# Expert routing of a decoder layer: one-hot products in float32r with the weight in two parts, smaller links of the routing chain, and part of VectorE's subtractions moved to GpSimd

### Which function is being tuned?

```python
# H = 256, I = 512, 8 experts, top 2; xf: 4096 tokens x 256
xn = (xf - mu) * rsqrt(var + LN_EPS) * ln_scale + ln_bias
probs = softmax(xn @ gate_w.T)
tk_probs, tk_idx = top_k(probs, 2)
tk_probs = tk_probs / (sum(tk_probs, -1, keepdims=True) + EPS)
w = sum(tk_probs[..., None] * onehot(tk_idx), axis=1)
out = swiglu(xf, sWg, sWu, sWd)                      # shared expert
for e in range(8):
    out = out + w[:, e:e+1] * swiglu(xf, Wg[e], Wu[e], Wd[e])
# swiglu(x, wg, wu, wd) = silu(x @ wg) * (x @ wu) @ wd
```

### What was edited?

- The one-hot tables become float32r. The weight column is replaced by a high and a low part, so a one-hot product has 3 x 72 = 216 columns where it had 2 x 71 = 142, and GpSimd makes three scaled tables per step where it made two.
- The routing chain is cut into ten pieces at steps 0 to 9 (before: twelve at steps 0 to 7), with the piece that finds each tile's expert at step 17. Counting moves from step 3 to 4, the one-hot tables from steps 7 to 14 to steps 9 to 16, what follows them from step 16 to 18.
- GpSimd makes the low part of the tokens (`m_xT`) for early tiles 0 to 8 and 18 to 23, which VectorE made. For experts 0 to 2 ScalarE makes the high and GpSimd the low parts of the gate and up weights at steps 2 to 7, one matrix a step; ScalarE and VectorE split the other ten matrices at steps 18 to 22. To have those experts' weights in time, the queue of their loads waits for each before the next.
- `hot_row` lies in the place of the last experts' split weights.

```diff
-COUNT_AT = 3
-HOT_AT = 7
+COUNT_AT = 4
+HOT_AT = 9
 HOT = 4
 NHOT = NT // HOT
 COLS = HOT * TOP
-SPLIT_FROM = HOT_AT + NHOT + 1
-PIECES = [1, 1, 2, 1, 2, 2, 2, 1]
+VALUES = 3
+NTV = NTM + NTM % 2
+EXPERT_AT = HOT_AT + NHOT
+LEARN_AT = EXPERT_AT + 1
+SPLITS = [(x, m) for x in range(NE) for m in range(2)]
+POOL_EXPERTS = 3
+POOL_SPLITS = 2 * POOL_EXPERTS
+POOL_FROM = 2
+
+
+def splits_at(s):
+
+
+    if POOL_FROM <= s < POOL_FROM + POOL_SPLITS:
+        return [s - POOL_FROM]
+    first = POOL_SPLITS + 2 * (s - LEARN_AT)
+    return [k for k in (first, first + 1) if s >= LEARN_AT and k < len(SPLITS)]
+
+
+def low_on_pool(i):
+
+    return i < HOT_AT or LEARN_AT <= i < EARLY_TILES
+
+
+POOL_LOWS = sum(low_on_pool(i) for i in range(EARLY_TILES))
+
+
+def lows_on_pool(i):
+
+
+    return sum(low_on_pool(s) for s in range(i + 1)) + sum(k < POOL_SPLITS for s in range(i) for k in splits_at(s))
...
-        hot_row = table("r_hot_row", [P, 2, COLS, P])
-        hot_tile = table("r_hot_tile", [P, 2, COLS, 2, NTM])
+        weight_high = table("r_weight_high", [P, NT, TOP], F32R)
+        weight_low = table("r_weight_low", [P, NT, TOP])
+        hot_tile = table("r_hot_tile", [P, 2, COLS, VALUES, NTV], F32R)
+        hot_row_at = T["place"]["X"] + 4 * KD * FI * (NE - 2)
+        hot_row = nc.alloc_sbuf_tensor_at("r_hot_row", [P, 2, COLS, P], F32R, offset=hot_row_at)
...
+        def wait_low(eng, i):
+
+
+            if isinstance(i, int) and i < EARLY_TILES:
+                if low_on_pool(i):
+                    eng.wait_ge(lows_pool, lows_on_pool(i))
+                else:
+                    eng.wait_ge(t_in, sum(not low_on_pool(n) for n in range(i + 1)))
+            else:
+                eng.wait_ge(t_in, at(i, 1, 1 - POOL_LOWS))
...
+                    if 0 < s <= POOL_EXPERTS:
+
+                        sp.wait_ge(w_in, 32 * s)
                     for name in ("Wg", "Wu"):
                         sp.dma_start(T[name.upper()][:, s, :, :], T[name][s, :, :].rearrange("(k p) n -> p k n", p=P)).then_inc(w_in, 16)
-                if 0 <= s - SPLIT_FROM < NE:
-                    if s == SPLIT_FROM:
-                        sp.wait_ge(slots_done, 5)
-                    sp.dma_start(WD[:, s - SPLIT_FROM, :, :],
-                                 T["Wd"][s - SPLIT_FROM, :, :].rearrange("(k p) n -> p k n", p=P)).then_inc(wd_in, 16)
+                for x in (2 * (s - LEARN_AT), 2 * (s - LEARN_AT) + 1):
+                    if 0 <= x < NE:
+                        if x == 0:
+                            sp.wait_ge(slots_done, 6)
+                        sp.dma_start(WD[:, x, :, :], T["Wd"][x, :, :].rearrange("(k p) n -> p k n", p=P)).then_inc(wd_in, 16)
...
-            for q in range(NHOT):
+            def token_low(i):
+
+                e = i % 2
+                pool.wait_ge(t_high, i + 1)
+                pool.tensor_tensor(xT[1][:, e, :, :], turned_tile(i, e), xT[0][:, e, :, :], ALU.subtract).then_inc(lows_pool, 1)
+
+            def weight_part_low(k):
+                x, m = SPLITS[k]
+                w, high, low = SPLIT[m]
+                pool.wait_ge(w_high, k + 1)
+                pool.tensor_tensor(low[:, x, :, :], w[:, x, :, :], high[:, x, :, :], ALU.subtract).then_inc(lows_pool, 1)
+
+            def hot_values(q):
+
                 e = q % 2
+                one = hot_tile.bitcast(F32)[:, e, :, 0, :]
                 pool.wait_ge(hot_done, 2 * q + 2)
-                pool.tensor_tensor(hot_tile[:, e, :, 1, :], hot_tile[:, e, :, 0, :], columns(weight, q, NTM), ALU.mult).then_inc(tile_hot, 1)
-                pool.wait_ge(tile_hot, 2 * q + 1)
-                pool.tensor_tensor(hot_tile[:, e, :, 0, :], hot_tile[:, e, :, 0, :], columns(token, q, NTM), ALU.mult).then_inc(tile_hot, 1)
-            pool.wait_ge(slots_done, 5)
+                pool.tensor_tensor(hot_tile[:, e, :, 1, :], one, columns(weight_high.bitcast(F32), q, NTV), ALU.mult).then_inc(tile_hot, 1)
+                pool.tensor_tensor(hot_tile[:, e, :, 2, :], one, columns(weight_low, q, NTV), ALU.mult).then_inc(tile_hot, 1)
+                pool.wait_ge(tile_hot, VALUES * q + 2)
+                pool.tensor_tensor(hot_tile[:, e, :, 0, :], one, columns(token, q, NTV), ALU.mult).then_inc(tile_hot, 1)
+
+            for s in range(EARLY_TILES):
+                if low_on_pool(s):
+                    token_low(s)
+                for k in splits_at(s):
+                    if k < POOL_SPLITS:
+                        weight_part_low(k)
+                if 0 <= s - HOT_AT < NHOT:
+                    hot_values(s - HOT_AT)
+            pool.wait_ge(lows_pool, POOL_LOWS + POOL_SPLITS)
+            pool.wait_ge(slots_done, 6)
...
-                    pe.wait_ge(tile_hot, 2 * q + 2)
+                    pe.wait_ge(tile_hot, VALUES * q + VALUES)
                     for c in range(COLS):
                         mm = pe.matmul(inverse, hot_row[:, q % 2, c, :], hot_tile[:, q % 2, c, :, :].rearrange("p v n -> p (v n)"),
                                        start=(q == 0 and c == 0), stop=(q == NHOT - 1 and c == COLS - 1))
-                    mm.then_inc(inverted, 1)
+                    mm.then_inc(sums_done, 1)
...
+                    if c == 1:
+                        yield
...
+                link(dve.tensor_copy(weight_high[:, :, :], weight[:, :, :]))
+                link(dve.tensor_tensor(weight_low[:, :, :], weight[:, :, :], weight_high.bitcast(F32)[:, :, :], ALU.subtract))
                 yield
...
-                    if shift in (2, 8):
+                    if shift == 4:
...
-                yield
                 link(dve.tensor_tensor(slot[:, :, :], ps[:, 0, :, :], sums[:, a, :, :], ALU.add))
                 link(dve.tensor_tensor(slot[:, :, :], slot[:, :, :], over_t(tiles[:, :]), ALU.add))
+                yield
...
+                dve.tensor_tensor(slots[:, :], inverse[:, 2 * NTV:2 * NTV + NTM], slots[:, :], ALU.add).then_inc(slots_done, 1)
...
-                if t := tile(0):
+                if (t := tile(0)) and not (isinstance(t[0], int) and t[0] < EARLY_TILES and low_on_pool(t[0])):
...
-                for _ in range(PIECES[s] if s < len(PIECES) else 0):
+                if s <= HOT_AT or s == EXPERT_AT:
                     next(chain, None)
                 if 0 <= s - HOT_AT < NHOT:
                     one_hot(s - HOT_AT)
-                if s == SPLIT_FROM:
+                if s == LEARN_AT:
                     slots_learn()
-                x = s - SPLIT_FROM
-                if 0 <= x < NE:
-                    for m, (w, high, low) in enumerate(SPLIT):
-                        dve.wait_ge(w_high, 2 * x + m + 1)
+                for k in splits_at(s):
+                    if k >= POOL_SPLITS:
+                        x, m = SPLITS[k]
+                        w, high, low = SPLIT[m]
+                        dve.wait_ge(w_high, k + 1)
                         dve.tensor_tensor(low[:, x, :, :], w[:, x, :, :], high[:, x, :, :], ALU.subtract).then_inc(w_low, 1)
...
-                x = s - SPLIT_FROM
-                if 0 <= x < NE:
-                    if x == 0:
+                for k in splits_at(s):
+                    x, m = SPLITS[k]
+                    w, high, low = SPLIT[m]
+                    if x < POOL_EXPERTS and m == 0:
+                        act.wait_ge(w_in, 32 * (x + 1))
+                    if k == POOL_SPLITS:
                         act.wait_ge(w_in, 16 * 2 * NE)
-                    for w, high, low in SPLIT:
-                        act.activation(high[:, x, :, :], w[:, x, :, :], ACT.Copy).then_inc(w_high, 1)
+                        act.wait_ge(sums_done, 1 + NHOT)
+                    act.activation(high[:, x, :, :], w[:, x, :, :], ACT.Copy).then_inc(w_high, 1)
```

More of the change, by code:

```diff
@@ L1552, in phase_ffn @@
         token = table("r_token", [P, NT, TOP])
-        tile_no = table("r_tile_no", [P, NTM])
+        tile_no = table("r_tile_no", [P, NTV])
         row_no = table("r_row_no", [P, P])
@@ L1558, in phase_ffn @@
         expert = table("r_expert", [P, NTM])
-        hot_row = table("r_hot_row", [P, 2, COLS, P])
-        hot_tile = table("r_hot_tile", [P, 2, COLS, 2, NTM])
+        weight_high = table("r_weight_high", [P, NT, TOP], F32R)
[3 more added lines that the diff above has]
+        hot_row = nc.alloc_sbuf_tensor_at("r_hot_row", [P, 2, COLS, P], F32R, offset=hot_row_at)
+        assert 2 * COLS * P <= 2 * KD * FI
         assert place[0] <= T["place"]["WD"] + 4 * NE * KF * D
@@ L1563, in phase_ffn @@
         ps = psY[:, 1, :].rearrange("p (k t e) -> p k t e", k=2, e=NE)
-        inverse = psY[:, 1, 0:2 * NTM]
+        inverse = psY[:, 1, 0:VALUES * NTV]
         gathered = [sem("m_gathered_even"), sem("m_gathered_odd")]
-        t_done, t_high, t_in = sem("m_t_done"), sem("m_t_high"), sem("m_t_in")
+        t_done, t_high, t_in, lows_pool = sem("m_t_done"), sem("m_t_high"), sem("m_t_in"), sem("m_lows_pool")
```

(44 more changed lines are left out.)

### What does the profiler show before the change?

The page is one execution under the profiler, slowest core; times in us unless marked ns, Lnnn a source line. Parts: engine busy times, 40 slices in busy tenths (PEclk is TensorE's granted clock), DMA queues, the critical chain, the costliest instruction groups (busy, mean ns, idle before and its releaser), DMA issues. The chain is left out here.

```text
span 1745.3 us, 35512 instructions
## 1 busy us (share of the span) xinstructions
PE 1687.5 (97%) x11894; PEld 1099.2 (63%) x11895; DVE 1380.1 (79%) x2621; ACT 1099.0 (63%) x2272; POOL 358.0 (21%) x433
## 2 busy tenths in 40 slices
PE   7999999999999999999999999997899999999998
PEld 3443333333333333356689999986788888888887
DVE  6789999999999999734678999985757666666664
ACT  5338888888888888842577777773235545545552
POOL 2000000000000000031042222221120455555540
PEclk9759999999999999999999999998999999999999
DMA  6601211111111111144311221115525333333335
GB/s 217 189 15 26 43 31 33 32 30 30 30 30 30 30 30 30 36 140 134 117 49 43 104 99 50 43 53 177 170 73 161 48 53 51 53 54 51 51 57 166
DMA packets 93594, 124.80 MB, mean 72 GB/s; under 512 B 19307, under 2 KB 72863, under 8 KB 92863
## 3 DMA queue, kind: packets, MB, share of 16 engines
q1 hardware_dynamic: 75696, 99.34, 20.0%
q0 software_dynamic: 13728, 18.88, 6.8%
q10 hardware_dynamic: 4047, 4.91, 0.9%
HBM read 71.25 MB, written 46.60 MB: 68 GB/s over the span
## 5 line engine op out<-in xcount | busy, mean ns | idle before, releaser
L506 DVE TENSOR_REDUCE half_max<-psA 128x1 f32<-128x512 f32 x1024 | 633.6, 684 | 17.6 <-PE psA L559 16.3
L538 ACT ACTIVATE PT<-psB 128x1024 f32<-128x1024 f32 x512 | 518.5, 1025 | 129.5 <-PE psB L569 129.3
L559 PE MATMUL psA<-KS,QS 48*128 48x512 f32 x1024 | 401.4, 471 | 4.0 <-PEq L104 2.0
L569 PE MATMUL psB<-QS,KS 50*128 50x512 f32 x1024 | 369.4, 459 | 0.2 <-ACT PT L538 0.2
L588 PE MATMUL psO<-PT,VG 128*32 128x256 f32 x4096 | 331.2, 396 | 4.5 <-ACT OU L528 0.4
L559 PEld LDWEIGHTS psA<-KS,QS 48*128 48x128 f32 x1024 | 164.9, 193 | 225.0 <-DVE half_max L506 167.3
L588 PEld LDWEIGHTS psO<-PT,VG 128*32 128x32 f32 x4096 | 82.3, 108 | 194.5 <-issue 118.2
L1401 ACT ACTIVATE x_probs<-x_scores,x_neg_max 128x77 f32<-128x77 f32 x512 | 176.3, 358 | 6.4 <-DVE x_neg_max L1304 6.3
L1804 PE MATMUL m_psY<-swd_high,m_hT 128*128 128x256 f32 x760 | 158.9, 292 | 10.8 <-DVE m_hT L1939 10.7
L569 PEld LDWEIGHTS psB<-QS,KS 50*128 50x128 f32 x1024 | 147.0, 188 | 13.1 <-ACT PT L538 10.6
L1249 PE MATMUL psYx<-VO,x_ET 128*128 128x256 f32 x640 | 146.0, 383 | 1.0 <-ACT x_ET L1420 0.5
(11 more groups left out here) (228 smaller groups left out, 2685.8 us busy)
## 6 DMA issues: line engine op xcount, KB each, us to landing
QS<-q_parts SPq DMA_DIRECT2D x96, 128.0 KB
q_parts<-part SPq DMA_DIRECT2D x16, 512.0 KB, 4.3
OT<-OU SPq DMA_DIRECT2D x16, 512.0 KB, 3.7
mx_kept<-cx_mx SPq DMA_DIRECT2D x8, 616.0 KB, 5.5
cx_mx<-mx_kept SPq DMA_DIRECT2D x4, 1232.0 KB, 7.8
KS<-k_parts SPq DMA_DIRECT2D x32, 128.0 KB
xf_rows<-XF SPq DMA_DIRECT2D x32, 128.0 KB, 1.7
acc<-X SPq DMA_DIRECT2D x32, 128.0 KB, 1.8
```

The costliest lines, as they stand in the source:

```text
L506: dve.tensor_reduce(half_max[:, h * (TB // 2) + t % (TB // 2), n:n + 1], psA[:, bank_of(slot, 2 * v + r), :], axis=AX.X, op=ALU.max).then_ ...
L538: act.activation(PT[:, k % 4, 2 * a:2 * a + 2, :].rearrange("p h n -> p (h n)"), psB[:, u % 2, :, :].rearrange("p a n -> p (a n)"), ACT.Ex ...
L559: pe.matmul(psA[:, bank_of(slot, m), :], QS[top:top + KQ, slot, h // 2, t * P:(t + 1) * P], KS[top:top + KQ, slot, n * HALF:(n + 1) * HALF ...
L569: mm = pe.matmul(psB[:, u % 2, r, :], KS[top:top + KM, slot, c * P:(c + 1) * P], QS[top:top + KM, slot, a, half * HALF:(half + 1) * HALF], ...
```

### What were the times without the change?

| | us |
|---|---|
| median of 3 runs (range) | 1744.55 (1741.53 to 1755.4) |
| profiled execution, span | 1745.3 |
| TensorE busy | 1687.5 (97%) |
| VectorE busy | 1380.1 (79%) |
| ScalarE busy | 1099.0 (63%) |
| GpSimd busy | 358.0 (21%) |

### What happened to the run time?

About level: a run takes 0.47% less time than it did.

| | before | after |
|---|---|---|
| median, us | 1744.6 | 1737.4 (1731.2 to 1741.3) |
| ratio to before, 95% interval | | 0.9953 (0.9940 to 0.9966) |
| profiled span, us | 1745.3 | 1735.3 |
| last product of the stage before to first gate product, start to start, us | 2.73 | 4.60 |
| first gate product to first transpose of gathered tokens, us | 142.70 | 133.46 |

The medians differ by 7.2 us; by the ratio the changed kernel is about 8 us faster. The last product of the stage before this one starts at 1197.4 us of the span in one profile and at 1195.7 in the other; in kernels with the same code up to there it started anywhere from 1190.4 to 1199.6 us. So lengths are compared from that start: up to the first transpose of gathered tokens it is 145.43 us before and 138.06 after, 7.4 us less.

What follows compares the result with a forecast made beforehand. TensorE was taken to set the pace where the change acts. Gains of 5.5 (waits), 5.5 (one-hot products) and 1.5 (splitting) less 1.5 sum to 11 us, giving 1733.5; predicted 1734 us, 8 in 10 between 1727 and 1749.

Steps and rivals of the forecast that it cites:

- The products' rate: One-hot steps: eight float32r instructions of 216 columns at about 0.12 us each, about 0.95 us against 2.11, 1.0 us less a step.
- The strongest way to the other side: One-hot products: float32r below 256 columns four times slower per column, 10 us lost in place of 5.5 gained, 1749 us.
- GpSimd's third pass: One-hot steps: a third GpSimd pass of 1.14 us costs roughly 0.3 us a step, more in the first; products net 5.5 gained.
- Waits in the routing steps: TensorE's waits for `m_hT` and in counting, 10.5 us, about 8.5 in routing pieces: 3 us to stay, 5.5 gained.
- The start: Start of the stage: token subtraction 0 now stands behind GpSimd's constants, about 1 us lost.
- The half microsecond for the first gather: End of splitting: the first gather stands behind the last subtraction, 0.5 us lost.
- Splitting: Splitting steps of about 5.1 us, 2.1 us idle in 35: five instead of eight remain, 1.5 us gained.

### Why was the prediction right, and why its sum was too large?

The prediction was 1734 us, 11 us gained, within 1%. The kernel took 1737.4 us at the median, a ratio of 0.9953 (0.9940 to 0.9966), about 8 us; between the last product of the stage before and the first transpose of gathered tokens (the stretch in what follows) the profiles show 7.4 us less, 138.06 after 145.43. The direction and the places were right. Two terms were too large, because GpSimd's new work also holds up VectorE and closes a loop with it; splitting brought less and the start cost more than estimated as well.

**Main cause.** Of the 7.4 us, the one-hot products in float32r are the largest single part: with them put back in float32 and nothing else changed, this stretch was 4.4 us longer (a ratio of 0.9972 in place of 0.9953). Half of their work is gone (8 instructions in 0.96 us where 16 took 1.95, eight times). The other part is the shorter waits for `m_hT` in the routing steps, 3.85 us by the lengths of the steps, and 0.84 us from splitting in fewer steps; the start gave 1.4 us back. These parts come from the lengths of the steps; by them the one-hot steps give 4.1 us. The 4.4 of the kernel with float32 products is close to it: its steps were 6.59 us long where the kernel before had 6.56. All these shares are read from traces, whose equal steps repeat to a few hundredths of a microsecond; the measured times alone do not separate the two kernels.

**The products' rate: right.** The prediction took 0.12 us an instruction for 216 columns, as for 256, and 0.95 us for eight; measured 0.96 in steps that begin with a wait. The strongest way to the other side, float32r below 256 columns at four times the time per column (a factor that no row showed), did not happen: eight instructions took 0.89 us with 216 columns and 0.85 us with 144, where they did not wait.

**GpSimd's third pass: mis-sized.** The prediction counted 8.0 us saved by the products and 2.5 us lost to the third pass. With the weight's low column left out, and so two passes, the kernel took 1728.1 us (ratio 0.9918) and the stretch was 4.5 us shorter; the lengths of the one-hot steps alone give 4.35. The two errors partly cancel: the products alone are worth 8.8 us, the stretch with float32 products (142.4 us) less the one with two float32r columns (133.6). What was missed is that the pass was set against the slack ahead of its use only. It also closes a loop. VectorE makes the tables, GpSimd scales them in 3.5 us, VectorE's next token subtraction (`m_xT`) is held until GpSimd's last pass ends (1.07 us instead of 0.42), and only then come VectorE's addition `m_y` and the next tables. That loop is 5.98 us long, against 5.51 us for a step with two passes, so five of the eight steps pay 0.47 us each; while the loop settles, the first pays 1.3 us, the second nothing and the third 0.7. The profile shows only 0.23 us of idle time per step ahead of the products. By the starts, the first product follows the matmul before it after 0.51 us instead of 0.12, and eight of them take 0.96 us instead of 0.89; that makes up the 0.47.

**Waits in the routing steps: mis-sized.** This is TensorE waiting for `m_hT`, the operand of the down product, behind a routing piece on VectorE. Predicted 5.5 us gained, measured 3.85. The estimate named only the length of the pieces and the token subtraction, and no effect of GpSimd's new work on VectorE. But GpSimd now subtracts weights for 2.4 us in six of these steps, and in five of the six one VectorE operation on SBUF operands lasts until it ends or just beyond: 0.91 us for one that takes 0.42, 0.98, 0.77 and 0.62 us for ones that take 0.17, and 0.51 for one of 0.42. With that subtraction taken off GpSimd (the low parts of three experts left out) the stretch was 2.6 us shorter, and its waits for `m_hT` fell from 6.2 to 3.7 us. Without the holding the term would have been about 6.4 us by estimate, 3.85 + 2.6. Operations with an operand in PSUM (`m_y` took its 0.42 us under each subtraction that it met) and a reduction (0.41 us) were not held, nor was a copy of a single element. This agrees with the Trainium skill, "SBUF — State Buffer", section "Who interferes with whom", which says that a VectorE instruction with two SBUF inputs contends with a GpSimd instruction that reads SBUF, that copies and `tensor_scalar` can enter modes that take the shared port pair too, and that reductions never do.

**The parts of the change depend on each other.** With the chain cut and placed as before and GpSimd's work kept, the kernel took 1753.2 us, slower than before the change (ratio 1.0041), and the stretch was 14.3 us longer than in the changed kernel. Three small operations lasted 1.99, 2.32 and 2.34 us instead of 0.42 and 0.20, TensorE's waits for `m_hT` grew by 9.6 us, and most of the rest went with the granted clock, which fell to half for 3.4, 3.6 and 7.0 us about the ends of waits of 4.6, 4.1 and 4.1 us. So here the smaller pieces are what lets the work move to GpSimd: they keep VectorE out of its way. What they would give without that work was not measured. The tokens' subtractions belong with the weights': with the tokens' back on VectorE and the weights' left on GpSimd the stretch was 4.0 us longer, since VectorE's subtraction of 0.42 us then lasted up to 2.6 us under GpSimd's weights and the gate products waited for it.

**The start: right in kind, too small.** One microsecond was expected for the first token tile's subtraction standing behind GpSimd's constants; the first gate product came 1.9 us later (4.60 against 2.73 us after the stage before), of which 1.4 were left at the first transposes of `m_silu`. With tile 0 alone back on VectorE the first gate product came at 2.72 us again and the stretch was 2.2 us shorter, too little for the times to resolve. Part of that is not the move: there the granted clock rose from 0.50 to 1.00 about 5.7 us after the last product of the stage before, in the kernels before and after the change about 9 us after it, and the first transposes came 1.1 us sooner than even in the kernel before. The half microsecond for the first gather was not seen in the changed kernel: the first gathered transpose came 3.21 us after the transposes of `m_silu`, as before. There is little room, though: with tile 0 back it waited 0.21 us for its gather and came at 3.58.

**Splitting: too large.** Predicted 1.5 us for three steps fewer, measured 0.84 up to the first gathered transpose. Only seven of the eight old steps lengthen that stretch, so two fall away. They cost 0.49 us each (5.09 against 4.60), and the first of the rest costs 1.45 us more than an ordinary step where it cost 1.32.

**What stays open.** The pieces, the tokens and the early weights were not measured one by one on the kernel before, only by taking each back from the changed kernel, and they interact; so their shares of the 3.85 us are not split. Differences of 1 to 3 us are read from the traces' step lengths, as the times do not resolve them. The runs do not say what sets the moment at which the clock rises at the start.

### What carries over to other kernels?

Work moved from VectorE to GpSimd isn't free for VectorE: while GpSimd reads two SBUF operands, one small SBUF operation of VectorE can be held for the rest of GpSimd's instruction, so plan what VectorE does in that window, or give it PSUM operands and reductions. Short pieces of a side chain matter most where the other engine's instructions are long. When a producer on a helper engine gets one more pass, look for the loop that it closes (tables, scaling, the next tables) and compare its whole length with the step, not the pass with the slack ahead of its consumer. Before step lengths of two traces are compared, look whether the granted clock is the same in them: here it was part of two differences that looked like waits or an earlier start alone.

### What did the runs show of the hardware?

- A float32r matmul of 144 columns followed the one before after 0.11 us, one of 216 columns also after 0.11, one of 256 after 0.12; the two instructions of a float32 product of 142 or 144 columns took 0.12 us each. Going from 216 columns to 144 bought 0.04 us in eight.
- GpSimd's subtraction of two SBUF operands took 0.74 us for 256 elements, 2.39 us for 1024; ScalarE's copy of 1024 took 1.05 us and VectorE's subtraction 1.22.
- A wait shown as 0.23 us ahead of a matmul went with a step of 5.98 us, against 5.51 with two passes and no wait: the idle time in the profile was about half of what this wait cost.
- GpSimd can be held too: its second pass took 1.35 us instead of 1.15 where VectorE's `m_xT` had started 0.08 us earlier (1254.15 against 1254.23), and its `m_xT` 0.85 us instead of 0.74 where VectorE's `r_value` had started 0.16 us earlier.
- With the routing chain cut as before, the granted clock fell from 1.00 to 0.50 about the ends of waits of 4.6, 4.1 and 4.1 us, and 256-column matmuls then followed each other after 0.21 us instead of 0.12. In the kernel before the change the longest wait for `m_hT` was 2.1 us, and the clock stayed at 1.00 once it had risen at the start of the stage.
